# Second layer's query features kept on partitions: features turned by a product instead of transposes, loops written out, VectorE's order respaced

## The chip, the cores and the metric

The program runs on one core of a Trainium2 chip. The metric is the device time of one execution in microseconds; the figure of a kernel is the median of its runs. Engines are named as in the profile: PE (TensorE's matmuls), PEld (its weight loads), DVE (VectorE), ACT (ScalarE), POOL (GpSimd), SP (the queue that issues most DMAs).

## What is computed

An input of 32 x 256 tokens of 128 features passes two layers. The first one adds to x an attention (16 heads of 8, a position table of sines, softmax) and a feed-forward network in which each token goes to one of eight experts. The second one adds a linear attention and a gated network with two shared experts and six routed ones, run twice. The change touches the linear attention of the second layer most:

```python
def favor_features(data, proj):          # data: q or k, proj: 64 x 8
    dn = data / math.sqrt(hd)
    norm_sq = 0.5 * jnp.sum(dn * dn, axis=-1, keepdims=True)
    comb = jnp.einsum('bhnd,md->bhnm', dn, proj) - norm_sq
    comb = comb - jnp.max(comb, axis=-1, keepdims=True)
    return jnp.exp(comb) / math.sqrt(m) + EPS
...
q_p = favor_features(q, projection_matrix)
k_p = favor_features(k, projection_matrix)
kv = jnp.einsum('bhnm,bhnv->bhmv', k_p, v)
out = jnp.einsum('bhnm,bhmv->bhnv', q_p, kv)
out = out / (jnp.einsum('bhnm,bhm->bhn', q_p, k_sum)[..., None] + EPS)
```

The maximum is over the 64 features of one head and token. The product with `kv` contracts over features, so PE wants the queries' features with features on partitions.

## The kernel before

The program is a row of stages. `norm_block` normalises the input in 16 chunks and makes the router's logits. `attention_block` runs the first layer's attention, one of 32 batches per period; woven into its start is the choice of experts (`choice_parts`): softmax, a search in 15 iterations for each expert's limit (DVE counts, PE sums), then the places of the tokens. `expert_block` runs the chosen experts on 23 slot tiles. `second_block` runs the second layer.

Up to the second layer the steady part of each stage is a hardware loop: `over_chunks` (L151), the search (L389 on DVE, L486 on PE), `over_periods` (L533), `over_slot_tiles` (L1137) and SP's own. In the choice, ACT first takes an exponential (L476), then fills buffers with zeros (L929 to L936), then copies weights (L939) and takes the sine of the position table (L943); PE first turns the sines (L987) and then the probabilities (L483), and DVE copies those out (L383) to start the search.

The second layer is already written out: 32 runs (4 token groups of 128 make a run of 512 tokens; 16 groups of them, each run twice), each of eight slots k = 0 to 7. In a slot PE makes for one step x (two shared, six routed) the product `up` (L135 to L137, three products of rounded halves), then side jobs of the attention, then the gate's product, then the down product of an earlier step (L2085, `down_step`), and at k = 3 the biases (L2094). DVE takes gate times hidden (L1715), the silu (L1725 or L1721), the routing weight (L1730), and side jobs written by hand into `slot` (L1822): moments and norm of the next run (in every second run only, a "norm run" below), values, masks, routing, `normalise` of the attention's output (L1782 to L1786) and `feature`. Each engine runs its own instruction list in the order written; semaphores tie them.

The features, per run: four jobs K0, Q0, K1, Q1 (keys, queries; two halves of 128 tokens). PE's `comb` (L1999) writes 128 tokens x 1024 values (16 heads x 64) into the PSUM pair `s_ps_c`; DVE takes the maximum per head (L1750) and subtracts it (L1752); ACT takes the exponential (L1878), and adds a small constant for keys (L1881). The queries' features are then turned by PE in eight transposes (L2010, `turn_q`, at k = 3 and 6) into `s_ps_c` and copied out by ACT with the constant (L1887). A job of `s_ps_c` starts only when the one before it has been read; the order is K0, Q0, K1, TQ0, Q1, TQ1, counted by `c_made` and `c_read`.

Of the kernel before, what the change touches and what calls it, by code (L numbers as in the profile page):

```python
# [146 lines left out]
def over_chunks(eng, first, body, last):  # L147
# [3 lines left out]
    with eng.Fori(0, halves - 1) as i:  # L151
        body(Chunk(i, 0), Chunk(i, 1))
        body(Chunk(i, 1), Chunk(i + 1, 0))
# [4 lines left out]
def norm_block(nc, core, x_dram, pack_dram):  # L158

    with ExitStack() as ctx:  # L160
# [24 lines left out]
        def _(sp):  # L185
# [8 lines left out]
            with sp.Fori(0, TILES // CHUNK // 2 - 1) as i:  # L194
# [112 lines left out]
Parts = collections.namedtuple("Parts", "shift_probs search limit pick place exp_probs sum_counts sum_ties sum_slots slots_ready")  # L307


def choice_parts(nc, core, ctx, held, ps, ps_n, room):  # L310
# [64 lines left out]
    def search(dve):  # L375
# [13 lines left out]
        with dve.Fori(0, STEPS) as i:  # L389
# [88 lines left out]
    def sum_counts(pe):  # L478

        same = field(core, "same_expert")  # L480
# [5 lines left out]
        with pe.Fori(0, STEPS) as i:  # L486
# [24 lines left out]
    return Parts(shift_probs, search, find_limits, pick, place, exp_probs, sum_counts, sum_ties, sum_slots, slots_ready)  # L511
# [9 lines left out]
def over_periods(eng, slot, between):  # L521
# [31 lines left out]
def attention_block(nc, core, slots_in, stack):  # L553
# [10 lines left out]
    with ExitStack() as ctx:  # L564
# [183 lines left out]
        def _(sp):  # L748
# [54 lines left out]
            with sp.Fori(0, BATCH // 2 - 1) as i:  # L803
# [120 lines left out]
        def _(act):  # L924
            choice.exp_probs(act)
            act.wait_ge(nought_ready, 1 + BASE)
# [10 lines left out]
            for u, name in enumerate(("wk", "wq")):  # L937
                for g in range(G):
                    act.activation(wkq[:, u].rearrange("p (j d g) -> p j d g", d=HD, g=G)[:, :, :, g],  # L939
                                   field(core, name)[:, g * P:(g + 1) * P].rearrange("p (j r d) -> p j r d", j=4, r=4)[:, :, 0, :],  # L940
                                   ACT.Copy).then_inc(turned_w, 1)
            act.wait_ge(reduced, 9 + BASE)
            act.activation(pe_t[:, :], ang[:, :], ACT.Sin).then_inc(pe_ready, 1)  # L943
# [40 lines left out]
        def _(pe):  # L984
            pe.wait_ge(pe_ready, 1 + BASE)
# [143 lines left out]
def over_slot_tiles(eng, slot):  # L1129
# [7 lines left out]
    with eng.Fori(0, pairs) as i:  # L1137
# [174 lines left out]
def second_block(nc, core, out_dram, slots_out, wide_dram, kq_dram):  # L1312
# [14 lines left out]
    with ExitStack() as ctx:  # L1327
# [51 lines left out]
        rows = sb("s_rows", [P, 4, 2, 2 * P], F32R)  # L1379
# [45 lines left out]
        read = [sem(f"s_read_{name}") for name in JOBS]  # L1425
        nc.all_engine_barrier()
# [52 lines left out]
        def _(pool):  # L1479
# [60 lines left out]
            def add_rows(r, run=None):  # L1540
# [4 lines left out]
                if run:  # L1545
                    beside_feature(run, 1)
# [12 lines left out]
            def slot(k, prev, run, nxt, far):  # L1559
# [10 lines left out]
                if k == 1 and prev and prev.cyc == 0:  # L1570
                    pool.wait_ge(written, 16 * prev.group - 16 + BASE)
                    carry_wait(core, pool)
                    beside_feature(run, 1)
# [13 lines left out]
                if k == 4 and prev and prev.cyc == 1:  # L1587
                    pool.wait_ge(cur_ready, 4 * prev.b + 4 + BASE)
                    pool.wait_ge(read[OUT], prev.b + 1 + BASE)
                    if run:  # L1590
                        beside_feature(run, 3)
# [684 lines left out]
```

## Time and profile before

| | |
|---|---|
| runs, median (lowest to highest) | 2082.07 us (2081.54 to 2082.41) |
| the profiled execution, its own time | 2083.43 us |
| its span in the trace | 2081.6 us |
| busy PE / DVE / ACT / POOL | 1786.3 / 1749.2 / 1168.7 / 569.4 us |
| norm stage | about 0 to 61 us |
| choice and attention | 61 to 816 us |
| experts | 824 to 932 us |
| second layer | 939 to 2081 us |
| mean granted clock | 0.973 |

The busy shares are averages over four stages with different limits, so a stage has to be read by itself: by the busy time of a stretch of it, and by what each engine does, instruction by instruction, in one period. An operation's duration in the trace is not its price: instructions of one engine overlap at their ends, so the price is the distance from one start to the next.

### The profile page before, as it was taken

What the parts mean: (1) busy time and instruction counts of PE and PEld (TensorE: products, weight loads), DVE (VectorE), ACT (ScalarE), POOL (GpSimd) and SP (SyncE); (2) the same over time, 40 slices, a digit from 0 to 9 for tenths busy, and PEclk for the clock granted to TensorE, in tenths of its full rate; (3) what the DMA queues carried; (4) which work ended last, traced back from release to release, by engine and by line L of the source; (5) the groups of instructions that cost most, each with busy time, mean ns of one, the idle gap of its engine ahead of it and who ended that gap; (6) DMA issues with size and microseconds to landing.
All of it is one profiled execution on the core that took longest, in us unless ns stands there. A gap on an engine that the chain in (4) does not pass through costs nothing.

```text
span 2081.6 us, 42856 instructions
## 1 busy us (share of the span) xinstructions
PE 1786.3 (86%) x12976; PEld 1327.1 (64%) x12976; DVE 1749.2 (84%) x3785; ACT 1168.7 (56%) x1861; POOL 569.4 (27%) x801
## 2 busy tenths in 40 slices
PE   7124999999999995874999999989999999999997
PEld 6112565555555653764777777767777777777775
DVE  6468888888888883444999999999999999999997
ACT  3300555555555553432776766666767676666675
POOL 3100344444444443004022121131221211303210
PEclk9995999999999997996999999999999999999999
DMA  4302333333333321652323332323232323332322
GB/s 159 120 13 68 104 107 108 97 102 108 106 96 103 109 86 31 167 157 53 96 81 104 84 107 78 102 86 99 82 108 84 101 86 94 91 93 87 102 88 67
DMA packets 162664, 198.39 MB, mean 95 GB/s; under 512 B 18704, under 2 KB 105712, under 8 KB 162272
## 3 DMA queue, kind: packets, MB, share of 16 engines
q1 hardware_dynamic: 158368, 188.17, 30.4%
q0 software_dynamic: 4160, 8.53, 1.5%
q8 instruction: 71, 1.16, 0.2%
q14 instruction: 65, 0.53, 0.1%
HBM read 125.15 MB, written 54.53 MB: 86 GB/s over the span
## 4 chain that ended last, share of the span: by engine, by line
DVE 23%; PE 19%; issue 7%; ACT 4%; DMA 1%; POOL 1%; DVEq 0%; SPq 0%; POOLq 0%; ACTq 0%
PE s_ps_d L2085 6%; DVE s_gh L1715 5%; DVE s_gh L1725 4%; DVE s_h L1730 3%; PE s_ps_c L1999 2%; DVE s_fmax L1750 2%; ACT s_h L1867 1%; PE s_ps_u L135 1%; PE s_ps_u L137 1%; PE s_ps_u L136 1%; PE s_ps_n L2031 1%; DVE s_h L1721 1%; PE s_ps_c L1990 1%; DVE s_acc L1735 1%; PE s_ps_d L2094 1%
## 5 line engine op out<-in xcount | busy, mean ns | idle before, releaser
L844 DVE TENSOR_REDUCE a_mx<-a_ps_a 128x2 f32<-128x512 f32 x512 | 328.8, 683 | 65.4 <-PE a_ps_a L1023 61.5
L956 ACT ACTIVATE a_ex<-a_ps_s 128x1024 f32<-128x1024 f32 x256 | 261.9, 1024 | 185.4 <-PE a_ps_s L1044 182.5
L2085 PEld LDWEIGHTS s_ps_d<-pack,s_h 128*128 128x128 f32 x2048 | 255.3, 191 | 100.0 <-DVE s_h L1730 56.4
L2085 PE MATMUL s_ps_d<-pack,s_h 128*128 128x128 f32 x2048 | 281.4, 280 | 36.7 <-DVE s_h L1730 21.9
L1867 ACT ACTIVATE s_h<-s_ps_u,s_half_ub 128x512 f32<-128x512 f32 x256 | 176.1, 688 | 178.2 <-PE s_ps_u L137 178.2
L1872 ACT ACTIVATE s_th<-s_ps_g,s_half_b 128x512 f32<-128x512 f32 x256 | 174.9, 683 | 66.7 <-PE s_ps_g L137 40.4
L1023 PE MATMUL a_ps_a<-a_kz,a_qs 128*128 128x512 f32 x512 | 187.7, 432 | 25.2 <-DVE a_mx L844 8.8
L1715 DVE SCALAR_TENSOR_TENSOR s_gh<-s_ps_g,s_gate_b,s_h 128x512 f32<-128x512 f32 x256 | 190.3, 743 | 1.6 <-ACT s_h L1867 1.2
L1044 PE MATMUL a_ps_s<-a_qm,a_kz 128*128 128x256 f32 x1024 | 191.2, 309 | 0.0
L1059 PE MATMUL a_ps_o<-a_ex,a_vs 128*32 128x256 f32 x2048 | 163.6, 391 | 3.4 <-ACT a_ex L956 1.3
L1750 DVE TENSOR_REDUCE s_fmax<-s_ps_c 128x16 f32<-128x1024 f32 x128 | 155.4, 1214 | 8.3 <-PE s_ps_c L1999 8.3
L1752 DVE TENSOR_TENSOR s_feat<-s_ps_c,s_fmax 128x1024 f32<-128x1024 f32 x128 | 156.7, 1224 | 4.4
L1044 PEld LDWEIGHTS a_ps_s<-a_qm,a_kz 128*128 128x128 f32 x1024 | 142.5, 190 | 18.7 <-issue 15.7
L1725 DVE SCALAR_TENSOR_TENSOR s_gh<-s_th,s_gh 128x512 f32<-128x512 f32 x192 | 142.3, 741 | 6.6
L1730 DVE TENSOR_TENSOR s_h<-s_gh,s_wide_w 128x512 f32<-128x512 f32 x192 | 132.9, 692 | 6.5
L1878 ACT ACTIVATE s_feat<-s_feat 128x1024 f32<-128x1024 f32 x128 | 134.5, 1051 | 0.0
L1023 PEld LDWEIGHTS a_ps_a<-a_kz,a_qs 128*128 128x128 f32 x512 | 89.5, 192 | 58.6 <-ACT a_full L950 19.0
L135 PE MATMUL s_ps_g<-s_x_hi,s_gate_hi 128*128 128x512 f32 x256 | 122.4, 478 | 3.2 <-DVE s_gh L1715 2.9
L135 PE MATMUL s_ps_u<-s_x_hi,s_up_hi 128*128 128x512 f32 x256 | 122.9, 480 | 0.0
L1999 PE MATMUL s_ps_c<-s_stack_p,s_rows 128*128 128x256 f32 x512 | 94.0, 306 | 19.7 <-DMA s_rows<-kq_dram 10.5
L1574 POOL TENSOR_TENSOR s_res<-x,pack 128x512 f32<-128x512 f32 x16 | 17.6, 1097 | 314.5 <-DVE s_fmax L1750 314.5
L137 PE MATMUL s_ps_g<-s_x_lo,s_gate_hi 128*128 128x512 f32 x256 | 101.4, 396 | 0.0
(324 smaller groups left out, 3791.5 us busy)
## 6 DMA issues: line engine op xcount, KB each, us to landing
s_wide_w<-wide_dram SPq DMA_DIRECT2D x192, 256.0 KB, 3.4
s_rows<-kq_dram SPq DMA_DIRECT2D x96, 256.0 KB, 4.0
stack<-a_halves SPq DMA_DIRECT2D x64, 256.0 KB, 2.0
a_kz<-a_ks SPq DMA_DIRECT2D x256, 64.0 KB, 2.1
a_ks<-stack SPq DMA_DIRECT2D x96, 128.0 KB, 2.7
a_qs<-stack SPq DMA_DIRECT2D x96, 128.0 KB, 2.6
kq_dram<-s_kq_hi SPq DMA_DIRECT2D x32, 256.0 KB, 3.6
kq_dram<-s_kq_lo SPq DMA_DIRECT2D x32, 256.0 KB, 3.6
```

Source lines behind the costliest of these rows:

```text
L135: pe.matmul(out, lh, rh, start=start, stop=False)
L844: dve.tensor_reduce(mx[:, r.par, t, 4 * g + 2 * jp:4 * g + 2 * jp + 2], ps_a[place % 2][:, :].rearrange("p (h k) -> p h k", h=2), AX.X, AL ...
L956: act.activation(ex[:, u % 2], ps_s[u % 2][:, :].rearrange("p (j q) -> p j q", j=4), ACT.Exp).then_inc(exped, 1)
L1023: pe.matmul(ps[:, :], qs[:, r.par, g, t * P:(t + 1) * P], kz[:, r.par, g, 2 * jp:2 * jp + 2, :], start=True, stop=True).then_inc(rows_made, 1)
L1044: last = pe.matmul(ps_s[u % 2][:, j * SEQ:(j + 1) * SEQ], kz[:, b.par, g, j, kt * P:(kt + 1) * P], qm[:, g, :], start=True, stop=True)
L1715: dve.scalar_tensor_tensor(gh[:, x % 2], ps_g[x % 2][:, :], gate_b[:, x:x + 1], h[:, x % 2], ALU.add, ALU.mult).then_inc(gh_ready, 1)
L1725: dve.scalar_tensor_tensor(gh[:, x % 2], th[:, x % 2], 1.0, gh[:, x % 2], ALU.add, ALU.mult).then_inc(full_ready, 1)
L1730: dve.tensor_tensor(h2[:, x % 2], gh[:, x % 2], wide_w[:, e % WIDE, :], ALU.mult).then_inc(h2_ready, 1)
L1750: dve.tensor_reduce(fmax[:, i % 2, :], ps, AX.X, ALU.max).then_inc(f_own, 1)
L1867: act.activation(h[:, x % 2], ps_u[:, :], ACT.Identity, bias=half_ub[:, x:x + 1], scale=0.5).then_inc(h_ready, 1)
L1872: act.activation(th[:, x % 2], ps_g[x % 2][:, :], ACT.Tanh, bias=half_b[:, x:x + 1], scale=0.5).then_inc(th_ready, 1)
L2085: last = pe.matmul(ps_d[:, tiles(t)], h2[:, x % 2, tiles(t)], step(x)[4], start=x == 0 and t == 0, stop=x == STEPS - 1 and t == GROUP - 1, ...
```

## The change

1. The queries' features are no longer subtracted on DVE and turned by PE. `comb` and the maximum stay; two small DVE instructions (`lowered`) write minus the maximum as a rounded part and a rest; PE turns these 32 columns (`turn_low`, one product onto 32 partitions), ACT copies them into 32 rows of `rows` that were zero (`low_rows`), and a second product (`comb_q`, eight products of 128 columns) writes the queries' features, maximum subtracted, with features on partitions. ACT's exponential reads that from PSUM, and a second ACT pass adds the constant (`exp_q`).
2. `rows` has two buffers; DVE prepares `stack_q` once; some waits of POOL, SP and PE are set anew.
3. In the choice, ACT copies weights and takes the sine before it fills zeros, and PE turns the probabilities first (`turn_probs`).
4. All hardware loops are written out.
5. DVE's order in a slot of the second layer is respaced, so that an instruction less often follows the one whose result it reads; `normalise` now stands behind the feature of k = 0, the values of k = 5 and the mask of k = 6 stand inside the silu. PE's biases at k = 3 stand behind `up` and `turn_low`.

```diff
-    with eng.Fori(0, (BATCH - 4) // 2) as i:
+    for i in range((BATCH - 4) // 2):
...
             choice.exp_probs(act)
+            for u, name in enumerate(("wk", "wq")):
...
+            act.wait_ge(reduced, 9 + BASE)
+            act.activation(pe_t[:, :], ang[:, :], ACT.Sin).then_inc(pe_ready, 1)
             act.wait_ge(nought_ready, 1 + BASE)
...
         def _(pe):
+            choice.turn_probs(pe)
             pe.wait_ge(pe_ready, 1 + BASE)
...
+            def lowered(r, i):
...
+                dve.tensor_scalar(low[:, 0, :], fmax[:, i % 2, :], -1.0, None, ALU.mult).then_inc(c_read, 1)
+                dve.wait_ge(c_read, CJ * r.b + job + 1 + BASE)
+                dve.scalar_tensor_tensor(low[:, 1, :], fmax[:, i % 2, :], -1.0, low[:, 0, :].bitcast(F32),
+                                         ALU.mult, ALU.subtract).then_inc(low_made, 1)
...
+            def low_rows(r, t):
+                act.wait_ge(low_turned, 2 * r.b + t + 1 + BASE)
+                act.activation(rows[96:P, r.side, :, 1, tiles(t)], ps_c[96:P, 0:P].unsqueeze(1).broadcast_to([32, 4, P]),
+                               ACT.Copy).then_inc(low_in, 1)
...
+                act.activation(qpt[:, :, t, :], ps_c[:, :].rearrange("p (c n) -> p c n", c=C), ACT.Exp).then_inc(c_read, 1)
+                act.wait_ge(c_read, CJ * r.b + job + 1 + BASE)
+                act.activation(qpt[:, :, t, :], qpt[:, :, t, :], ACT.Copy, bias=8 * EPS).then_inc(q_ready, 1)
...
-            def turn_q(r, t, nxt=None):
+            def turn_low(r, t, nxt=None):
                 job = TQ1 if t else TQ0
                 pe.wait_ge(c_read, CJ * r.b + job + BASE)
-                pe.wait_ge(exped, 4 * r.b + 2 + 2 * t + BASE)
+                pe.wait_ge(low_made, 2 * r.b + t + 1 + BASE)
...
-                for c in range(C):
-                    last = pe.transpose(ps_c[:, tiles(c)], feat[:, 1, tiles(c)], ident)
+                pe.matmul(ps_c[96:P, 0:P], low[:, :, :].bitcast(F32).rearrange("p u h -> p (u h)"), ident, start=True,
+                          stop=True).then_inc(low_turned, 1)
+
+            def comb_q(r, t):
+                pe.wait_ge(low_in, 2 * r.b + t + 1 + BASE)
+                for x in range(C):
+                    last = pe.matmul(ps_c[:, tiles(x)], stack_q[:, x, :], rows[:, r.side, x // 2, 1, tiles(t)], start=True, stop=True)
                 last.then_inc(c_made, 1)
```

DVE in slot k = 0 of a run of the second layer, before; `s_h` is the weighted hidden tile that PE's down product waits for, `s_at` the attention's normalised output that PE turns, `s_fmax` and `s_feat` the feature's maximum and the subtracted values:

```order
L1730 TENSOR_TENSOR s_h<-s_gh,s_wide_w 128x512
L1782 TENSOR_SCALAR s_den<-s_ps_m 128x16 x2
L1784 RECIPROCAL s_rec<-s_den 128x32
L1786 TENSOR_TENSOR s_at<-s_ps_m,s_rec 128x128 x2
L1750 TENSOR_REDUCE s_fmax<-s_ps_c 128x16
L1752 TENSOR_TENSOR s_feat<-s_ps_c,s_fmax 128x1024
L1715 SCALAR_TENSOR_TENSOR s_gh<-s_ps_g,s_gate_b,s_h 128x512
```

The same place of DVE after the change, up to the query's feature of k = 1:

```order
L1735 TENSOR_TENSOR s_w<-s_lead,s_chosen 128x4x6
L1825 TENSOR_SCALAR s_den<-s_ps_m 128x16 x2
L1781 TENSOR_REDUCE s_fmax<-s_ps_c 128x16
L1829 RECIPROCAL s_rec<-s_den 128x32
L1796 TENSOR_TENSOR s_feat<-s_ps_c,s_fmax 128x1024
L1834 TENSOR_TENSOR s_at<-s_ps_m,s_rec 128x128 x2
L1741 SCALAR_TENSOR_TENSOR s_gh<-s_ps_g,s_gate_b,s_h 128x512
L1750 SCALAR_TENSOR_TENSOR s_h<-s_th,s_gh 128x512
L1767 TENSOR_TENSOR s_acc<-s_cur,s_ps_d 128x512
L1781 TENSOR_REDUCE s_fmax<-s_ps_c 128x16
L1788 TENSOR_SCALAR s_low<-s_fmax 128x16
L1790 SCALAR_TENSOR_TENSOR s_low<-s_fmax,s_low 128x16
```

`s_at` has moved behind the maximum and the subtraction of the key's feature, and the query's feature ends in two instructions of 16 columns instead of one of 1024.

PE from the end of slot k = 2 to the gate of k = 3, before; `s_wt` carries the routing weights to the biases:

```order
L2085 MATMUL s_ps_d<-pack,s_h 128x128 x4
L2094 MATMUL s_ps_d<-pack,s_wt 128x128 x4
L135 MATMUL s_ps_u<-s_x_hi,s_up_hi 128x512
L136 MATMUL s_ps_u<-s_x_hi,s_up_lo 128x512
L137 MATMUL s_ps_u<-s_x_lo,s_up_hi 128x512
L2010 MATMUL s_ps_c<-pack,s_feat 128x128 x8
L135 MATMUL s_ps_g<-s_x_hi,s_gate_hi 128x512
```

The same place of PE after the change:

```order
L2179 MATMUL s_ps_d<-pack,s_h 128x128 x4
L135 MATMUL s_ps_u<-s_x_hi,s_up_hi 128x512
L136 MATMUL s_ps_u<-s_x_hi,s_up_lo 128x512
L137 MATMUL s_ps_u<-s_x_lo,s_up_hi 128x512
L2098 MATMUL s_ps_c<-pack,s_low 32x128
L2188 MATMUL s_ps_d<-pack,s_wt 128x128 x4
L2104 MATMUL s_ps_c<-s_rows,s_stack_q 128x128 x8
L135 MATMUL s_ps_g<-s_x_hi,s_gate_hi 128x512
```

The biases have moved behind the small product that turns the maximum, and stand between it and the eight products that need what ACT makes of it.

ACT at the start of the choice, before; `a_nought` is the source of the zero fills, `a_ang` the angles of the position table:

```order
L476 ACTIVATE c_work<-c_work 128x512
L929 ACTIVATE a_kz<-a_nought 128x4096 x2
L932 ACTIVATE a_ks<-a_nought 128x2048
L932 ACTIVATE a_qs<-a_nought 128x2048
L934 ACTIVATE a_one_rows<-a_nought 2x1024
L935 ACTIVATE a_mrow<-a_nought 128x1024
L936 ACTIVATE a_vs<-a_nought 128x2048
L939 ACTIVATE a_wkq<-pack 128x32 x8
L943 ACT_TABLE_LOAD
L943 ACTIVATE a_pe_t<-a_ang 128x256
```

The same place of ACT after the change:

```order
L476 ACTIVATE c_work<-c_work 128x512
L931 ACTIVATE a_wkq<-pack 128x32 x8
L935 ACT_TABLE_LOAD
L935 ACTIVATE a_pe_t<-a_ang 128x256
L939 ACTIVATE a_kz<-a_nought 128x4096 x2
L942 ACTIVATE a_ks<-a_nought 128x2048
```

The weight copies and the sine have moved ahead of all zero fills.

## Rows read from the trace of the kernel before

**Rows 1.** A stretch: us, busy us (instructions) per engine, clock, DMA share, GB/s.

```profile
1600.00:2000.00 400.00, 374.47 (x2758) 298.81 (x2757) 386.44 (x745) 272.00 (x481) 94.00 (x102) 1.00 0.32 94
```

**Rows 2.** Timeline, PE, the biases of four runs: start, us, engine, line, operation.

```profile
1570.87 1.15 PE L2094 MATMUL s_ps_d<-pack,s_wt 8*128 8x128 f32 x8
1603.72 1.15 PE L2094 MATMUL s_ps_d<-pack,s_wt 8*128 8x128 f32 x8
1636.60 1.15 PE L2094 MATMUL s_ps_d<-pack,s_wt 8*128 8x128 f32 x8
1672.39 1.15 PE L2094 MATMUL s_ps_d<-pack,s_wt 8*128 8x128 f32 x8
```

**Rows 3.** Timeline, DVE, slot k = 0 of one run.

```profile
1593.26 0.26 DVE L1782 TENSOR_SCALAR s_den<-s_ps_m 128x16 f32<-128x16 f32 x2
...
1593.94 0.49 DVE L1786 TENSOR_TENSOR s_at<-s_ps_m,s_rec 128x128 f32<-128x128 f32 x2
1594.34 1.22 DVE L1750 TENSOR_REDUCE s_fmax<-s_ps_c 128x16 f32<-128x1024 f32 x1
1595.59 1.22 DVE L1752 TENSOR_TENSOR s_feat<-s_ps_c,s_fmax 128x1024 f32<-128x1024 f32 x1
1596.73 0.74 DVE L1715 SCALAR_TENSOR_TENSOR s_gh<-s_ps_g,s_gate_b,s_h 128x512 f32<-128x512 f32 x1
```

**Rows 4.** Timeline, PE, places of one run of the second layer.

```profile
1572.75 1.04 PE L2010 MATMUL s_ps_c<-pack,s_feat 128*128 128x128 f32 x8
1573.54 0.48 PE L135 MATMUL s_ps_g<-s_x_hi,s_gate_hi 128*128 128x512 f32 x1
...
1592.98 0.72 PE L1999 MATMUL s_ps_c<-s_stack_p,s_rows 128*128 128x256 f32 x4
1593.54 0.39 PE L135 MATMUL s_ps_g<-s_x_hi,s_gate_hi 128*128 128x512 f32 x1
...
1594.23 1.05 PE L2085 MATMUL s_ps_d<-pack,s_h 128*128 128x128 f32 x8
1595.04 0.48 PE L135 MATMUL s_ps_u<-s_x_hi,s_up_hi 128*128 128x512 f32 x1
...
1595.82 0.38 PE L2058 MATMUL s_ps_n<-pack,s_at 128*128 128x128 f32 x2
```

**Rows 5.** Timeline, ACT, two operations of one run.

```profile
1596.87 0.57 ACT L1895 ACTIVATE s_wt<-s_ps_m 8x512 f32<-8x512 f32 x1
1597.35 1.04 ACT L1878 ACTIVATE s_feat<-s_feat 128x1024 f32<-128x1024 f32 x1
```

**Rows 6.** Timeline, start of the choice: ACT.

```profile
80.28 0.42 ACT L943 ACTIVATE a_pe_t<-a_ang 128x256 f32<-128x256 f32 x1
```

**Rows 7.** Timeline, the choice: PE's turning of the probabilities.

```profile
81.23 1.06 PE L483 MATMUL a_ps_s<-pack,probs 128*128 128x128 f32 x4
```

**Rows 8.** Timeline, the choice: DVE; the last row is an iteration's first instruction.

```profile
67.24 0.69 DVE L380 TENSOR_TENSOR probs<-c_work,c_row 128x512 f32<-128x512 f32 x1
82.33 0.69 DVE L383 COPY a_ot<-a_ps_s 128x512 f32<-128x512 f32 x1 [14.40 <-PE a_ps_s L483]
...
96.06 0.16 DVE L391 TENSOR_TENSOR c_cand_i<-c_best_i,c_bits_i 128x3 int32<-128x3 int32 x1 [0.49 <-DVE c_bit_f L402]
```

**Rows 9.** Timeline, PE, experts: two tiles' first products; in brackets idle time, releaser.

```profile
866.05 0.60 PE L1227 MATMUL e_ps_t<-pack,e_xs 128*128 128x128 f32 x4
870.88 0.65 PE L1227 MATMUL e_ps_t<-pack,e_xs 128*128 128x128 f32 x4 [0.94 <-DMA e_xs<-slots_in]
```

**Rows 10.** Timeline, DVE, attention: in the loop, and in the written-out tail.

```profile
256.11 0.17 DVE L850 TENSOR_SCALAR a_mx_hi<-a_mx 128x32 fp32r<-128x32 f32 x1
256.40 0.66 DVE L854 COPY a_mrow<-a_mx_hi 128x32 f32<-128x32 f32 x1
...
787.34 0.17 DVE L850 TENSOR_SCALAR a_mx_hi<-a_mx 128x32 fp32r<-128x32 f32 x1
787.55 0.76 DVE L854 COPY a_mrow<-a_mx_hi 128x32 f32<-128x32 f32 x1
```

More of the change, by code:

```diff
@@ L150, in over_chunks @@
     first(Chunk(0, 0))
-    with eng.Fori(0, halves - 1) as i:
+    for i in range(halves - 1):
         body(Chunk(i, 0), Chunk(i, 1))
@@ L193, in _ @@
             load(Chunk(0, 1))
-            with sp.Fori(0, TILES // CHUNK // 2 - 1) as i:
+            for i in range(TILES // CHUNK // 2 - 1):
                 for par in range(2):
@@ L388, in search @@
         dve.wait_ge(vec, c.n + BASE)
-        with dve.Fori(0, STEPS) as i:
+        for i in range(STEPS):
             own = Chain(dve, bits_own, i * 6)
@@ L485, in sum_counts @@
         last.then_inc(turned, 1)
-        with pe.Fori(0, STEPS) as i:
+    def sum_counts(pe):
+        same = field(core, "same_expert")
+        for i in range(STEPS):
             pe.wait_ge(counted, DIGITS * i + DIGITS + BASE)
@@ L802, in _ @@
             prepare(1, 1)
-            with sp.Fori(0, BATCH // 2 - 1) as i:
+            for i in range(BATCH // 2 - 1):
                 for par in range(2):
@@ L1136, in over_slot_tiles @@
     pairs = (SLOT_TILES - 3) // 2
-    with eng.Fori(0, pairs) as i:
+    for i in range(pairs):
         for u in (1, 2):
@@ L1814, in head @@
             def head(r):
+                statistics(r)
                 moments(r)
                 norm(r)
-                values(r)
+                values(r, 0)
+                values(r, 1)
                 lower_rows(r)
                 logits(r)
-                router(r)
+                gate_sum(r)
+                compare_lower(r)
+                compare_upper(r)
+                choose(r)
             def slot(k, prev, run, nxt, far):
-                if k == 7 and nxt:
-                    router(nxt)
@@ L1825, in slot @@
-                if k == 0 and run:
-                    routed(run)
                 r, x = behind(k, 1, prev, run)
                 if r:
-                    silu(r, x)
-                r, x = behind(k, 2, prev, run)
-                if r and x == STEPS - 1:
-                    gather(r)
+                    gated(r, x)
+                if k == 3 and prev:
+                    finish(prev)
+                if k == 5 and nxt:
+                    values(nxt, 0)
+                if k == 7 and nxt:
+                    gate_sum(nxt)
@@ new lines, in slot @@
+                if r:
+                    silu(r, x)
+                if k == 0 and run:
+                    lead_weight(run)
+                if k == 3 and prev:
+                    rms_norm(prev, (0,))
+                if k == 5 and nxt:
+                    values(nxt, 1)
+                if k == 6:
+                    kv_mask(run)
+                if k == 7 and nxt:
+                    compare_lower(nxt)
+                if r and x >= NS:
+                    weigh(r, x)
+                if k == 0 and run:
+                    both_weights(run)
@@ new lines, in slot @@
+                if k == 3 and nxt and nxt.cyc == 0:
+                    norm(nxt)
+                i = {0: 0, 1: 1, 2: 2, 4: 3}.get(k) if run else None
+                if i is not None:
+                    feature_max(run, i)
+                if k == 0 and prev:
+                    inverses(prev)
+                if k == 2 and nxt and nxt.cyc == 0:
+                    moments(nxt)
+                if i in (0, 2):
+                    feature_less(run, i)
+                if i in (1, 3):
+                    lowered(run, i)
@@ L1850, in slot @@
-                if run and k in (0, 1, 2, 4):
-                    feature(run, {0: 0, 1: 1, 2: 2, 4: 3}[k])
             over_runs(dve, head, slot)
@@ L2110, in slot @@
                     down_step(r, x)
-                    if x == NS - 1:
-                        biases(r)
                 if run:
                     up(run, k)
+                if run and k in (3, 6):
+                    turn_low(run, k // 6, nxt if k == 6 else None)
+                if k == 3 and r:
+                    biases(r)
                 if k == 0 and prev:
@@ L2151, in slot @@
                 if run and k in (3, 6):
-                    turn_q(run, k // 6, nxt if k == 6 else None)
+                    comb_q(run, k // 6)
             over_runs(pe, head, slot)
```

181 lines of the change are left out of this document (100 added, 81 removed).

## The prediction

> **What bounds the kernel now.** First the table of stages: the second layer takes 1142 of 2082 us, the attention 755, so a small gain per run of the second layer counts 32 times. Then busy time by stretch: in 400 us of the second layer DVE works 386 and PE 374 [rows 1]. That alone doesn't say which of the two sets the pace, as PE's durations overlap. The timeline does: DVE goes through a run without a gap (its slot k = 0 is an example, [rows 3]), while PE's groups, each at its smallest distance to the next, add up to 29.3 us in the run that goes from 1570.87 to 1603.72, 32.85 us [rows 2]. So PE waits some 3.5 us per run and DVE sets the pace. The next run is as long, 32.88; one with the layer norm takes 35.79 [rows 2], 2.9 more, which is DVE's norm work and shows again that nothing of DVE's is hidden. Then the timeline at the borders of the early stages, for idle time: at the start of the choice DVE stands 14.40 us for the probabilities, which PE turns only behind the sines [rows 6 to 8].
>
> **The change part by part.** The sum is made against the profiled execution's own 2083.43 us; the median of the runs is 1.36 lower, and that is taken off at the end.
>
> *Sines first.* DVE has the probabilities at 67.24 + 0.69 = 67.93 [rows 8]; PE needs 1.1 to turn them (81.23 to DVE's start at 82.33, [rows 7, 8]). With PE's turning ahead of the sines, DVE resumes at about 69.1 instead of 82.33: **-13.2**. The zero fills end some 4 us later; what needs them starts with the attention, after 15 iterations of the search that follow on this same path, so I cost that at nothing. If the cover were gone it would cost those 4.
>
> *Loops written out.* In the search DVE stands 0.49 between iterations, for an instruction of its own [rows 8]; a dependent pair of small instructions elsewhere takes some 0.1 less than that to no wait at all. 15 times between 0 and 0.6: **-6** (0 to -9). In the attention the only trace of the loop that I find is that L854 follows L850 after 0.29 in the loop and 0.21 in the written-out tail [rows 10]; 28 periods with one or two of these on the path give **-4** (0 to -8). In the experts every second tile, the first of the loop's body, finds its input late: 4.83 us from 866.05 to 870.88 with 0.94 of waiting [rows 9]; there are ten such waits of 0.5 to 0.9. SP issues that load behind the branch, so I take most of it: **-7** (-3 to -12). The norm stage is bound by PE's work and gives nothing.
>
> The Trainium skill ("Runtime: NRT & Kernel Launch", Instruction fetch mechanics) says that a taken branch to a target outside the prefetched pages stalls the engine until it is fetched. The pair of rows from the attention shows 0.08 and no such stall, so nothing in the sum is put down to it.
>
> *Features of the second layer, DVE.* Gone are two subtractions per run, each 1.14 to the next independent start (1595.59 to 1596.73, [rows 3]): -2.3. New are two pairs of instructions on 128 x 16; two like them take 0.26 [rows 3], with the wait between them some 0.31: +0.6. The respacing: the subtraction that reads the maximum starts 1.25 after it, while an instruction that reads nothing of the one before starts 1.14 after one of the same length [rows 3]. So a dependent neighbour costs 0.11, and about 13 of them per run are taken apart: -1.4. DVE's list falls from 32.85 to **29.8** us, and to 32.7 with the norm.
>
> The Trainium skill ("VectorE: DVE Perf Modes", The DRAIN you can't avoid) measured that a semaphore between instructions costs nothing extra, as the next one waits for the pipe anyway. By that the respacing is worth 0; the 0.11 of rows 3 speaks against it. It is a rival below.
>
> *Features, PE.* Gone are two groups of eight transposes, 0.79 each (1572.75 to 1573.54, [rows 4]). New are two groups of eight `comb_q` products with 128 columns of rounded data. The trace has none of these. With 256 columns a group of four takes 0.56 (1592.98 to 1593.54), 0.14 each; full-precision products of 128 columns take 0.81 for four (1594.23 to 1595.04), 0.20 each [rows 4]; transposes 0.10. So a group lies between 0.8 and 1.6; I take 1.0, near the rounded products and the transposes, as half the columns should not cost more than the whole. `turn_low` is one product, 0.2. PE's list becomes 29.3 + 2 x (0.2 + 1.0 - 0.8) = **30.1**, above DVE's.
>
> *New waits.* PE and DVE are then nearly even, so an instruction that comes late is felt. (a) `normalise` stands behind the key's maximum and subtraction, 1.25 + 1.14 later. PE's turning of the output (L2058) came at 1595.82, 1.5 after `s_at` was there at 1594.34 [rows 3, 4], so PE now stands about 1.0 in slot k = 1. (b) `turn_low` at k = 3 stood, as `turn_q`, behind the biases, 1.15 long [rows 2], which covered its wait for the subtraction of K1; now it stands ahead: 0.45. (c) values ahead of the silu at k = 5 make DVE wait for PE and then PE for the hidden tile: 0.45. (d) `comb_q` at k = 6 needs ACT's `low_rows`, like an ACT copy of 512 columns, 0.57 [rows 5], plus two handovers, behind cover of about 1.0: 0.3. Together 2.2. These come from laying the new order end to end with the prices above; each could be 0 or half a microsecond more. A plain run: 30.1 + 2.2 = 32.3, and I take 32.6 as DVE adds some of its own waits; before 32.85, so -0.25. A norm run: DVE's 32.7 and 1.3 of those waits in which DVE stands too, 34.0; before 35.75, so -1.75. Mean -1.0, times 32: **-32**.
>
> ACT gains two copies of 0.57 per run and keeps the rest [rows 5]; at 272 of 400 us [rows 1] it has room. `rows` with two buffers lets SP write a run earlier, which nothing waited for. The setup on DVE gets three instructions longer while DVE waits for POOL; at most **+1**.
>
> Sum: -13.2 - 6 - 4 - 7 - 32 + 1 = -61.2, so 2022.2 of profiled time and **2021 us** as a median.
>
> **The rivals.**
> 1. *The waits don't appear.* PE and DVE pass each other and a run takes the longer list: about 31.0 plain and 33.3 with norm, -2.15 per run instead of -1.0. For it: before, DVE ran with no gap at all. Against: four places above in which the order puts a reader in front of its data. 2021 - 37 = **1984**.
> 2. *`comb_q` pays the price of full precision*, 1.6 per group: +0.65 twice per run on PE, the longer list, +42: **2063**. For it: no row has rounded products under 256 columns.
> 3. *The respacing is worth nothing* (the rule above): DVE's list is 31.2; at most 1.4 x 32 = 45, and half of it where PE is the longer one: **2043**.
> 4. *Written-out loops bring nothing*, for the 0.49 and the late loads have other causes: +17, **2038**.
> 5. *Slower: ACT answers late.* `low_rows` stands between two PE groups of the same slot, at k = 3 and k = 6, and PE, with the gate's product and all behind it, stands at `comb_q` until it is done. If ACT is each time inside an operation of 1.04 [rows 5] when `turn_low` ends, a run gets up to 2.1 longer, 67 in all: **2088**. It decides from 61/32 = 1.9 per run on. For it: ACT would be busy over 70% of the run. Against: `low_rows` is ahead of the exponentials in ACT's list.
>
> **How the numbers follow.** Forecast 2021 (2005 to 2038): 0.46. Rival 1: 0.18. Rival 2: 0.13. Rival 3: 0.07. Rival 4: 0.08. Rival 5: 0.08. About 0.2% (4 us) is what a measurement of this kernel can tell from no change. Faster: the forecast and rivals 1 to 4 but for 0.01 of the second's upper end, 0.91. Rival 5 is split: 0.04 within 0.2%, 0.04 above, with that 0.01: slower 0.05. The range has to hold rival 1 (1984 less some 12 for the early stages' best ends) and rival 2 (2063 and a little): 1972 to 2066 leaves out rival 5 and the far ends of 1 to 3.
>
> **What would show it.** In the trace after: DVE's idle of 14.40 at the start of the choice gone; iterations of the search without the 0.49; expert tiles without the wait of every second one; `comb_q` groups at 0.8 to 1.2; PE idle before the turning of `s_at` (about 1.0) and before `turn_low` (0.45); plain runs at 32.6 and norm runs at 34.0. The prediction is wrong in its largest term if PE shows no waits at these places, or if `comb_q` takes 1.6.

## The result, and the profile after

| | before | after |
|---|---|---|
| median (lowest to highest) | 2082.11 us (2081.54 to 2082.41) | 2068.56 us (2066.14 to 2070.46) |
| ratio, 95% interval | | 0.9935, 0.9921 to 0.9949 |
| profiled execution, span | 2083.43, 2081.6 us | 2066.14, 2064.3 us |
| mean granted clock | 0.973 | 0.957 |

Faster by 13.6 us, where 61 were forecast; the time lies above the range. The ledger by stages, from the first or last start of the same instruction in both traces:

| up to | before | after | gained so far | this stage | forecast |
|---|---|---|---|---|---|
| search begins (DVE L383) | 82.33 | 69.58 | 12.8 | -12.8 | -13.2 |
| attention's first product | 145.9 | 126.2 | 19.7 | -6.9 | -6 |
| attention's last product | 803.3 | 777.8 | 25.5 | -5.8 | -4 |
| experts' last product | 930.9 | 900.0 | 30.9 | -5.4 | -7 |
| first biases of the second layer | 986.87 | 957.21 | 29.7 | +1.2 | +1 |
| end | 2081.6 | 2064.3 | 17.3 | **+12.4** | **-32** |

So the early stages gave what was forecast, and the second layer, 44 us worse than forecast, gave over a third of it back. First the timeline of the early stages after (DVE, then PE in the experts), beside [rows 8] and [rows 9]:

```profile
69.58 0.69 DVE L383 COPY a_ot<-a_ps_s 128x512 f32<-128x512 f32 x1 [1.21 <-PE a_ps_s L482]
...
74.20 0.16 DVE L391 TENSOR_TENSOR c_cand_i<-c_best_i,c_bits_i 128x3 int32<-128x3 int32 x1
...
854.70 0.60 PE L1231 MATMUL e_ps_t<-pack,e_xs 128*128 128x128 f32 x4
858.97 0.65 PE L1231 MATMUL e_ps_t<-pack,e_xs 128*128 128x128 f32 x4 [0.49 <-DMA e_xs<-slots_in]
```

DVE waits 1.21 instead of 14.40 us, and an iteration of the search begins without the 0.49. Of the experts' waits for their input a part has stayed, 0.49 in the rows shown.

Two stretches of the second layer after (columns as in [rows 1]):

```profile
1200.00:1600.00 400.00, 378.78 (x2805) 308.84 (x2805) 351.44 (x765) 290.19 (x496) 86.89 (x96) 0.98 0.32 94
1600.00:2000.00 400.00, 375.33 (x2723) 305.90 (x2723) 349.53 (x756) 287.21 (x495) 86.38 (x96) 0.97 0.30 90
```

DVE fell from 386 to 350 of 400 us, and the time didn't follow it. The clock column reads 0.97 and 0.98 where it read 1.00.

PE's biases after, one row per run, beside [rows 2]:

```profile
1130.92 1.15 PE L2188 MATMUL s_ps_d<-pack,s_wt 8*128 8x128 f32 x8
...
1163.99 1.16 PE L2188 MATMUL s_ps_d<-pack,s_wt 8*128 8x128 f32 x8
...
1198.02 1.15 PE L2188 MATMUL s_ps_d<-pack,s_wt 8*128 8x128 f32 x8
...
1234.08 1.15 PE L2188 MATMUL s_ps_d<-pack,s_wt 8*128 8x128 f32 x8
```

The runs take 33.07, 34.03 and 36.06 us; the next one takes 34.11. Before, four such runs took 32.85, 32.88, 35.79 and 35.70. Added up, 137.3 against 137.2: a plain run became 0.2 longer, the norm's work is spread over three runs, and its price is less by 1 us in one and paid again in another. This is one of the shorter groups of four; another takes 140.6 (33.08, 35.61, 37.93 and 34.02), and from the first biases to the last it is 1074.0 us against 1061.9 before. What PE waits for, in the same runs as the rows above:

```profile
1163.66 0.41 PE L2098 MATMUL s_ps_c<-pack,s_low 128*32 128x128 f32 x2 [0.30 <-DVE s_feat L1796]
...
1175.16 1.16 PE L2179 MATMUL s_ps_d<-pack,s_h 128*128 128x128 f32 x8 [0.22 <-DVE s_h L1762]
...
1189.35 0.44 PE L2152 MATMUL s_ps_n<-pack,s_at 128*128 128x128 f32 x2 [0.77 <-DVE s_at L1834]
...
1197.68 0.41 PE L2098 MATMUL s_ps_c<-pack,s_low 128*32 128x128 f32 x2 [1.13 <-DVE s_feat L1796]
```

These are the waits (a) at L2152, (b) at L2098 and (c) at L2179 of the prediction. (b) is 0.30 in a plain run, but 1.13 in the run whose slot k = 2 holds the norm's statistics ahead of K1's maximum. And behind that longest wait PE runs slower. The same four groups, 33 us apart, in PE's timeline (`comb_q` L2104, then the gate):

```profile
1165.08 1.11 PE L2104 MATMUL s_ps_c<-s_rows,s_stack_q 128*128 128x128 f32 x8
1166.02 0.45 PE L135 MATMUL s_ps_g<-s_x_hi,s_gate_hi 128*128 128x512 f32 x1
1166.31 0.39 PE L136 MATMUL s_ps_g<-s_x_hi,s_gate_lo 128*128 128x512 f32 x1
...
1199.10 1.25 PE L2104 MATMUL s_ps_c<-s_rows,s_stack_q 128*128 128x128 f32 x8
1200.14 0.74 PE L135 MATMUL s_ps_g<-s_x_hi,s_gate_hi 128*128 128x512 f32 x1
1200.68 0.63 PE L136 MATMUL s_ps_g<-s_x_hi,s_gate_lo 128*128 128x512 f32 x1
1201.10 0.63 PE L137 MATMUL s_ps_g<-s_x_lo,s_gate_hi 128*128 128x512 f32 x1
```

and the busy table of two equal stretches, one from each run:

```profile
1199.00:1203.50 4.50, 4.50 (x22) 4.09 (x21) 4.19 (x12) 4.41 (x5) 0.45 (x1) 0.62 0.19 64
1165.00:1169.50 4.50, 4.50 (x33) 4.08 (x32) 3.91 (x10) 4.41 (x6) 2.12 (x2) 1.00 0.30 91
```

In the first, at a mean granted clock of 0.62, PE gets 22 instructions done where it does 33 at the full level: for part of that stretch the clock stood at its lower level, 1.2 instead of 2.4 GHz. The Trainium skill ("TensorE: Matmul & The Clock Gate", What's actually happening) says that the clock gate follows how busy PE has been of late; the runs with filled waits below agree. Before the change the same column read 1.00 [rows 1].

### The profile page after: what moved, and what is told of

It reads as the page before. It is cut to its first block, busy times and chain, and to the rows that moved or that the text cites. A ratio compares the mean times of both kernels' runs of the same rounds, so it can differ in the third digit from the quotient of the medians.

```text
span 2064.3 us, 39720 instructions
## 1 busy us (share of the span) xinstructions
PE 1804.7 (87%) x13104; PEld 1363.2 (66%) x13104; DVE 1669.1 (81%) x3851; ACT 1226.6 (59%) x1925; POOL 564.2 (27%) x801
## 4 chain that ended last, share of the span: by engine, by line
PE 29%; DVE 17%; issue 5%; DMA 3%; POOL 1%; SPq 1%; ACT 0%; DVEq 0%; POOLq 0%; ACTq 0%
PE s_ps_d L2179 7%; DVE s_fmax L1781 5%; PE s_ps_c L2104 3%; DVE s_gh L1741 2%; DMA s_rows<-kq_dram 2%; DVE s_feat L1796 2%; DVE s_h L1750 2%; PE s_ps_g L135 2%; PE s_ps_c L2088 2%; PE s_ps_u L135 2%; PE s_ps_u L137 2%; PE s_ps_u L136 2%; PE s_ps_n L2125 2%; DMA kq_dram<-s_kq_hi 2%; PE s_ps_d L2188 1%
## 5 line engine op out<-in xcount | busy, mean ns | idle before, releaser
L2179 PEld LDWEIGHTS s_ps_d<-pack,s_h 128*128 128x128 f32 x2048 | 272.6, 197 | 59.5 <-DVE s_h L1762 26.7
L2179 PE MATMUL s_ps_d<-pack,s_h 128*128 128x128 f32 x2048 | 285.3, 284 | 13.2 <-DVE s_h L1762 10.9
L135 PE MATMUL s_ps_g<-s_x_hi,s_gate_hi 128*128 128x512 f32 x256 | 117.1, 457 | 0.0
L136 PE MATMUL s_ps_g<-s_x_hi,s_gate_lo 128*128 128x512 f32 x256 | 103.6, 405 | 0.0
L137 PE MATMUL s_ps_u<-s_x_lo,s_up_hi 128*128 128x512 f32 x256 | 103.2, 403 | 0.0
L136 PE MATMUL s_ps_u<-s_x_hi,s_up_lo 128*128 128x512 f32 x256 | 102.0, 399 | 0.0
```

Of the source, the lines that this page charges most:

```text
L135: pe.matmul(out, lh, rh, start=start, stop=False)
L136: pe.matmul(out, ll, rh, start=False, stop=False)
L137: return pe.matmul(out, lh, rl, start=False, stop=stop)
L2179: last = pe.matmul(ps_d[:, tiles(t)], h2[:, x % 2, tiles(t)], step(x)[4], start=x == 0 and t == 0, stop=x == STEPS - 1 and t == GROUP - 1, ...
```

## The experiments

**The early part alone.** The sines first and the loops written out, second layer untouched:

```diff
 kernel before
-    with eng.Fori(0, (BATCH - 4) // 2) as i:
+    for i in range((BATCH - 4) // 2):
...
+            choice.turn_probs(pe)
```

> The kernel before with the sines first, the probabilities turned first and all loops written out; the second layer as before. Theory A (the early part gave what was forecast, and the second layer alone gave it back): the first biases of the second layer come 29.7 us earlier in the changed kernel, and the second layer here is as before, so 2082.1 - 29.7 = 2052 us, granted clock at its full level throughout the second layer. Rival B (the written-out stages also disturb the second layer): over 2058 us.

2050.44 us, ratio 0.9850 (0.9834 to 0.9867). The second layer is as it was (plain 32.86, norm 35.7) with the clock at its full level, as theory A has it. The sines alone:

> The kernel before with the sines first and the probabilities turned first, loops and second layer as before. Prediction's term: 13.2 us less, 2069 us. Rival (what waits for the zero fills is late then): 2073 us.

2069.09 us, ratio 0.9934 (0.9918 to 0.9951). So 14 us are the sines' and some 18 the loops'. The rest of the change, which is the second layer's, makes the kernel slower by 18 us (2068.56 against 2050.44).

**The new VectorE order alone**, features as before:

```diff
 the early part, and
-                    silu(r, x)
...
+                    gated(r, x)
...
+                if r:
+                    silu(r, x)
```

> Early part and the new VectorE order, but the queries' features subtracted, turned and copied as before (PE and ACT lists as before). If the spacing of dependent instructions is worth what the trace's 0.11 us each says (1.4 us per run on VectorE, which sets the pace there): 2052 - 45 = 2007 at most, some 2025 with the new waits behind normalise. If spacing is worth nothing, as the skill's measurement on copies has it: 2052 or, with the waits, up to 2070 us.

2051.35 us, 0.9850 (0.9834 to 0.9867): the new order is worth nothing, but not for the reason that the expectation gives. DVE's busy table over two stretches, and some of its instructions:

```profile
1200.00:1600.00 400.00, 372.69 (x2768) 297.59 (x2767) 370.76 (x742) 271.59 (x473) 88.11 (x97) 1.00 0.33 94
1600.00:2000.00 400.00, 371.99 (x2746) 297.72 (x2745) 370.07 (x740) 273.82 (x481) 86.42 (x96) 1.00 0.32 92
```

```profile
1245.45 0.74 DVE L1733 SCALAR_TENSOR_TENSOR s_gh<-s_ps_g,s_gate_b,s_h 128x512 f32<-128x512 f32 x1
1246.11 0.17 DVE L1693 TENSOR_TENSOR s_gb<-s_g,pack 128x24 f32<-128x24 f32 x1
...
1249.71 0.74 DVE L1733 SCALAR_TENSOR_TENSOR s_gh<-s_ps_g,s_gate_b,s_h 128x512 f32<-128x512 f32 x1
1250.49 0.69 DVE L1745 SCALAR_TENSOR_TENSOR s_gh<-s_th,s_gh 128x512 f32<-128x512 f32 x1
...
1253.72 1.22 DVE L1773 TENSOR_REDUCE s_fmax<-s_ps_c 128x16 f32<-128x1024 f32 x1 [1.11 <-PE s_ps_c L2060]
```

From L1733's start to the next start it is 0.66 when the next instruction doesn't read its result, and 0.78 when it does: the 0.11 of the prediction is there. The Trainium skill ("VectorE: DVE Perf Modes", The DRAIN you can't avoid) measured on copies that a semaphore costs nothing extra; these rows show a price. DVE's list is shorter by 4% (370 for 386). DVE then stands idle for PE, 1.11 us for the key's product here. The gain is real on the engine and not on the path.

**The clock.** PE's wait filled with work that nobody reads, first only at the wait of 1.13:

```diff
+                if k == 3 and nxt and nxt.cyc == 0 and run:
+                    after(WT, run.b + 1)
+                    for _ in range(5):
+                        pe.matmul(ps_m[:, :], up_hi[:, 0, :], x_hi[:, run.side, run.cyc, :], start=True, stop=True)
                 if run and k in (3, 6):
                     turn_low(run, k // 6, nxt if k == 6 else None)
```

> The changed kernel with five products of 512 columns (1.15 us, written to a free PSUM bank, read by nobody) just ahead of turn_low at k = 3 of those runs in which PE stands there 1.3 us. The wait stays, PE is active in it. Theory A (the clock falls because PE is idle there): no half stretches, about 2068 - 27 = 2041 us. Rival B (the clock falls for another reason): 2066 to 2070 us, half stretches as before.

2058.86 us, 0.9884 (0.9838 to 0.9930), between the two theories. Its four executions spread as their granted clocks do: 2069.12 at 0.963, 2060.10 at 0.967, 2057.61 at 0.968, 2047.91 at 0.971. Then in the wait for `s_at` at k = 1 too (four products), and one product at k = 3 of the other runs:

> The changed kernel with products that nobody reads in PE's two longest waits of every run (four ahead of the turning of the normalised output at k = 1, one or, in norm runs, five ahead of turn_low at k = 3), so that PE is active where it stands idle otherwise. Theory A (the granted clock falls for PE's idle time in these waits; at the full level the second layer is as long as before the change): no half stretches in the second layer, 2046 to 2052 us. Rival B (the clock falls for another reason): 2060 to 2070 us and half stretches as before.

2050.66 us, 0.9853 (0.9835 to 0.9872). The table over the same stretches as above, in 200 us pieces:

```profile
1200.00:1400.00 200.00, 194.83 (x1441) 157.79 (x1440) 178.36 (x387) 143.72 (x251) 46.84 (x52) 1.00 0.32 96
1400.00:1600.00 200.00, 196.67 (x1461) 160.07 (x1460) 177.75 (x382) 147.35 (x250) 43.51 (x47) 1.00 0.31 91
1600.00:1800.00 200.00, 194.98 (x1442) 157.70 (x1441) 178.57 (x397) 144.98 (x251) 47.99 (x53) 1.00 0.34 97
```

The clock stands at its full level throughout. Work added to PE made the kernel 17.9 us faster. So the clock is shown as the cause of some 18 us, and filling PE's idle time at these two places is what brings it back. Plain runs are still 33.06: at the full clock the new second layer is about as long as the old one (2050.66 against 2050.44 in the first experiment, each within the other's spread).

The length of a single wait doesn't decide it. With the new order alone PE has longer waits than the changed kernel (total, times, longest, from 1200 to 2000), and the clock column above reads 1.00 in the same stretches:

```profile
PE s_ps_d L2146 <- DVE s_h L1754: 20.9, 52, 1.6
PE s_ps_c L2060 <- DMA s_rows<-kq_dram: 12.7, 14, 2.2
```

What else about PE's work and idle time decides was not tried.

**The statistics out of the way of K1**, behind the feature; then also POOL's order mended:

```diff
-                if k == 2 and nxt and nxt.cyc == 0:
-                    statistics(nxt)
...
                 if i in (1, 3):
                     lowered(run, i)
+                if k == 2 and nxt and nxt.cyc == 0:
+                    statistics(nxt)
+                    moments(nxt)
```

> The changed kernel with the four statistics of slot k = 2 moved behind the key's maximum and subtraction. Theory A (PE stands 1.3 us at turn_low because the statistics delay the reading of K1, and the granted clock falls to half after it): the wait falls from 1.13 to about 0.3 in half of the runs (-13 us), the stretches at half the clock in the second layer go (-27 us): about 2030 us. Rival B (the clock falls for the many small waits of a whole run): only the wait goes, 2055 us, and the half stretches stay.

2094.96 us, 1.0062 (1.0045 to 1.0079), slower than the kernel before and outside both theories. Wait table, 1100 to 1700 (total, times, longest):

```profile
DVE s_cur L1774 <- POOL s_rms L1592: 11.2, 8, 1.4
```

POOL computes the norm's inverse deviation ahead of the rms (the scale of the run's output) in its list. With the moments late POOL is late with the rms, DVE with the weighted hidden tile behind it, and PE with the down product, and the clock falls (mean 0.949). With the rms first in POOL's list:

> As the run with the statistics of k = 2 late, which was slower because inverse_std stands ahead of the rms in POOL's list and waited for the later moments, so that VectorE waited for the rms; here POOL makes the rms first. Theory A (the wait at turn_low and the clock behind it): wait at turn_low 0.3 in every run, hardly a half stretch, 2040 us. Rival B (the norm's chain through VectorE, POOL, VectorE and PE's turning is what is late, wherever the statistics stand): 2060 us or more, PE waits at the turning of the normed rows or behind it.

2061.83 us, 0.9903 (0.9886 to 0.9919). The run that took 34.03 takes 33.17, so the wait at `turn_low` went as theory A has it; the norm runs behind it take about 35.3 and 35.1, with the clock low in some. The time is rival B's: what the one run gains the next ones pay.

**The waits (a) and (b) taken away one by one.** `normalise` back ahead of the feature (k = 0):

```diff
+                if k == 0 and prev:
+                    inverses(prev)
+                    normalise(prev)
                 i = {0: 0, 1: 1, 2: 2, 4: 3}.get(k) if run else None
```

> The changed kernel with inverses and normalise back ahead of the feature of slot k = 0. Theory A (PE's list plus its waits is the run; the wait for normalise at k = 1, 0.94 us from one product's end to the next start, is a term of it): the wait goes, 32 x 0.9 = 29 us less, 2040 us, less what the later reading of K0 costs. Rival B (VectorE's order has another chain of the same length behind it): 2062 to 2070 us, the wait shows up at another line.

2066.11 us, 0.9920 (0.9899 to 0.9940); plain runs 33.20. This is rival B's range. The wait is gone from L2152 and stands a little further on, 17 times 0.73 before the down product (1100 to 1700):

```profile
PE s_ps_d L2178 <- DVE s_acc L1767: 12.4, 17, 1.1
```

`turn_low` behind the biases, `comb_q` in the next slot (`if run and k == 4: comb_q(run, 0)` behind the gate, ACT's `exp_q` with it):

> The changed kernel with turn_low behind the biases of k = 3, and comb_q and ACT's exp_q behind the gate of k = 4. Theory A (the wait at turn_low, 0.4 us in plain and 1.3 in norm runs from one product's end, and the clock that falls behind it, are a term of the run): both go, some 0.6 us per run on average and 15 us of clock, 2025 to 2040 us. Rival B (a wait taken away at one place comes back at the next, as with normalise first and with the jobs in another order): 2060 us or more.

2060.20 us, 0.9902 (0.9885 to 0.9918). Again rival B's range. The clock is at 0.969 and the long waits of the norm runs are gone, but plain runs take 33.64: in the chain of waits ACT's exponential now stands before PE's next `comb`. So the gain is the clock's. The first query half finished before the second key half:

```diff
-        K0, Q0, K1, TQ0, Q1, TQ1 = range(CJ)
+        K0, Q0, TQ0, K1, Q1, TQ1 = range(CJ)
```

> The changed kernel with the jobs of the shared PSUM pair in another order: the first query half is finished (turn_low at k = 2, comb_q behind the gate of k = 3) before the second key half K1, whose feature moves from VectorE's slot 2 to its slot 3. Theory A (in the chain of waits VectorE alone carries slots k = 0 to 2, 11.3 us from K0's comb to turn_low, where PE has 8.8 us of work, and PE the rest, so a gain needs work taken out of that stretch): K1's 2.4 us leave it, turn_low no longer waits for it, plain runs 31 to 32 us, and with the shorter waits the clock holds: 2000 to 2035 us. Rival B (the run is set by its engines' waits wherever they stand): 2060 to 2075 us.

2105.56 us, 1.0106 (1.0089 to 1.0123): theory A falls, and the time is above rival B's too. Plain runs take 34.7, norm runs 36 to 38; PE waits for ACT's exponential between the jobs of `s_ps_c` and DVE for POOL's rms in more runs:

```profile
DVE s_cur L1774 <- POOL s_rms L1592: 29.2, 17, 2.1
```

VectorE's order put back, new features kept:

```diff
                     gated(r, x)
+                    silu(r, x)
+                    if x >= NS:
+                        weigh(r, x)
...
+                    denominators(prev)
+                    inverses(prev)
+                    normalise(prev)
```

> The changed kernel's features, but VectorE's order in the slots as before the change (nothing respaced, normalise and values at their old places). VectorE's list is 32.85 - 2.3 + 0.6 = 31.2 us per run. Theory A (the respaced order brings the waits, the features by themselves are a gain): 2050 - 32 x 1 = 2018 to 2040 us. Rival B (the features' new round trip over VectorE, PE and ACT brings them): 2055 to 2070 us.

2082.86 us, 0.9995 (0.9984 to 1.0005): theory A falls, and the time is above rival B's range. Plain runs take 32.95, but with statistics and moments ahead of K1's feature PE waits up to 1.5 at `turn_low` and the clock is at 0.955. The new features need the new order. With it they cost 17 us (2068.56 against 2051.35 for the order alone), and nothing once the waits are filled.

**The restacked rows.** `rows` is filled by way of DRAM (the keys and queries of a run, restacked). Here the features are made from the rows of the run before, so their data is another run's; SP's wait and ACT's copy are set to match:

```diff
-                pe.wait_ge(rows_in, 48 * r.b + 48 + BASE)
+                pe.wait_ge(rows_in, 48 * max(r.b, 1) + BASE)
...
-                    last = pe.matmul(ps_c[:, 4 * M * g:4 * M * g + 4 * M], rows[:, r.side, g, kq, tiles(t)], stack_p[:, :],
+                    last = pe.matmul(ps_c[:, 4 * M * g:4 * M * g + 4 * M], rows[:, before_side(r), g, kq, tiles(t)], stack_p[:, :],
```

> The changed kernel, but the features are made from the rows of the run before, so that PE never waits for the restacked rows' DMAs (the features' data is wrong, all instructions stay). Theory A (with VectorE's list shortened, the round trip of the keys and queries through DRAM is the next thing that is late, in the norm runs above all): the waits of the keys' first comb for the DMA (8.9 us in all) go and half stretches with them, 2045 to 2058 us. Rival B (that wait only covers one that follows): 2064 to 2070 us.

2056.19 us, 0.9864 (0.9847 to 0.9880), inside theory A's range. Plain runs stay at 33.07; in the norm runs PE's wait for the rows is gone. So the round trip through DRAM costs the changed kernel some 12 us. How much of it comes by way of the clock is not shown: the mean clocks of its four executions are 0.958 to 0.962, those of the changed kernel 0.955 to 0.959.

**Is VectorE's list the path at all?** One maximum over 4 of 64 features, first on the kernel with the filled waits, in slot k = 1 and in k = 4:

```diff
-                dve.tensor_reduce(fmax[:, i % 2, :], ps_c[:, :].rearrange("p (h m) -> p h m", m=M), AX.X, ALU.max).then_inc(f_own, 1)
+                dve.tensor_reduce(fmax[:, i % 2, :], ps_c[:, :].rearrange("p (h m) -> p h m", m=M)[:, :, 0:(4 if i == 1 else M)], AX.X, ALU.max).then_inc(f_own, 1)
```

> The kernel with filled waits (2050.7 us), but the maximum of the first query half (slot k = 1) is taken over 4 of the 64 features of a head, about 1.0 us less of VectorE's work (this leaves out part of the maximum). Theory A (VectorE carries the chain in slots k = 0 to 2 alone): 0.8 to 1.0 us per run, 2018 to 2027 us. Rival B (no engine's list but a chain through all engines of nearly equal length sets the run): 2045 to 2052 us.

> As e13, but the maximum of the second query half (slot k = 4) is the short one; the same work less on VectorE, outside the stretch. Theory A: nothing, 2046 to 2053 us. Rival C (VectorE's list sets the run wherever the work stands): the same gain as e13, 2018 to 2027 us.

2041.91 us (0.9803, 0.9786 to 0.9819) and 2043.77 (0.9813, 0.9797 to 0.9830): some 9 and 7 us less than with the waits filled, outside the ranges of all theories. The gain is all in the norm runs and those beside them; plain runs take 33.08 and 33.07. The filling products could hide a gain in plain runs. So without them:

> The changed kernel without filling products, with the maximum of the first query half (slot k = 1) over 4 of 64 features, 1.0 us less for VectorE in the stretch k = 0 to 2 (this leaves out part of the maximum). Read by the plain runs without a half stretch, 33.07 us in the changed kernel. Theory A (VectorE carries the chain there): 32.1 to 32.4 us. Rival B (a chain through all engines of nearly equal length): 32.8 to 33.1 us.

> As e16, but the maximum of the second query half (slot k = 4) is the short one. Theory A: plain runs stay at 33.0 to 33.1 us, as PE carries the chain there. Rival C (VectorE's list sets the run wherever the work stands): 32.1 to 32.4 us, as in e16.

2050.11 us (0.9852, 0.9836 to 0.9869) and 2062.14 (0.9917, 0.9895 to 0.9939). Plain runs take 33.07 in both: a microsecond less on DVE changes nothing there, in neither place, so that the first one's theory A falls and its rival B holds. The shorter maximum at k = 1 takes the run of 34.03 to 33.31, by a shorter wait (b), whose longest falls from 1.1 to 0.4. Last, both edits of k = 0 and 1 at once:

> normalise ahead of the feature of k = 0 (as e5) and the short first query maximum (as e16) together; this leaves out part of the maximum. Theory D (two chains of equal length stand side by side in slots k = 0 to 2: PE's work with its wait for normalise, and VectorE's work): plain runs at the full clock 32.3 to 32.7 us, where each edit alone left 33.07 and 33.2. Rival (a third chain of the same length, elsewhere): 33.0 to 33.2 us.

2050.31 us (0.9847, 0.9831 to 0.9864); plain runs 33.2. Theory D falls as well, and the rival of a third chain holds: with `normalise` first, PE waits for `s_acc` (the run's output, summed) at k = 1, and DVE makes that ahead of the shortened maximum. The late statistics and the filled waits together:

> The changed kernel with the statistics of k = 2 behind the feature, the rms ahead of inverse_std on POOL, and products that nobody reads in PE's waits at k = 1 (four) and k = 3 (one). Theory A (the clock cost 18 us of the changed kernel and the late statistics some 0.1 to 0.5 us per run): 2038 to 2050 us.

2054.10 us (0.9866, 0.9849 to 0.9882), above the range: better than the late statistics alone (2061.83), not better than the filled waits alone (2050.66). The fastest kernel that computes all of it is the early part alone, 2050.44 us; the changed kernel with filled waits is level with it.

## Why the prediction was wrong, step by step

**The early stages: right.** Forecast -29.2 with the setup, the trace shows -29.7, the run without the rest -31.7. The search gave 0.46 per iteration, the attention 5.8 instead of 4 and the experts 5.4 instead of 7; that the sum came out so near is in part these two errors cancelling.

**VectorE's list: right in size.** From the first biases to the last, 31 runs, DVE is busy 1025.2 us before and 939.8 after: 2.8 less per run, where 3.05 was forecast (32.85 to 29.8). That the respacing is worth nothing (rival 3) is refuted for the engine and true for the time.

**PE's list: nearly.** `comb_q` takes 0.94 per group (1165.08 to 1166.02), not 1.0, so the rival of full-precision price is out; `turn_low` takes 0.33, not 0.2; 30.3 instead of 30.1.

**The new waits: the first step that failed.** The prediction put (a) at 1.0, (b) at 0.45, (c) at 0.45 and (d) at 0.3. A plain run shows 0.94, 0.39, 0.38 and nothing, from the end of one product's price to the next start. But a plain run is 33.07, so 2.8 over PE's list, not 2.2: about 1.1 us lies in handovers of 0.1 to 0.3 that no row calls a wait. "I take 32.6" was 0.5 low. The other error is "34.0" for a norm run and nothing for its neighbour. The prediction kept (b) at one size for all runs. Where the statistics stand ahead of K1's maximum it is 1.13 in the row, 1.2 by the measure of the 0.39. It knew both the order of DVE and that `turn_low` had lost the biases' cover, and didn't put the two together. At the full clock (filled waits) four runs take 33.07 + 34.02 + 35.5 + 34.1 = 136.7 against 137.2 before: -0.1 per run, where -1.0 was forecast. That is some 28 us of the 44: 15 for the plain price (0.47 in each of 32 runs), 13 for the norm's, which adds 4.4 to four plain runs where 2.8 was forecast.

**The clock: not in the prediction at all**, the second step that failed, 18 us by the filled waits. Every rival priced a wait at its own length. Here PE at half its clock for some microseconds follows the wait of 1.13 (the rows at 1199.10 above).

**Rival 1 and what bounds a run.** The prediction took the longer of two lists over a whole run (30.1 and 29.8) and added waits. The chain of waits of the changed kernel shows why the sum of a list doesn't set the pace; within a group each piece starts when the one above ends:

```profile
1440.12 0.41 PE s_ps_c L2098 x2
...
1462.27 0.49 PE s_ps_c L2088 x4
1462.76 0.02 issue
1462.78 1.23 DVE s_fmax L1781
...
1472.88 1.21 DVE s_feat L1796
1474.09 0.04 issue
1474.13 0.41 PE s_ps_c L2098 x2
```

From `turn_low` at k = 3 to K0's `comb` at k = 0 it runs on PE (with one detour over DVE at k = 5, for values and silu), from there to `turn_low` of the next run on DVE: K0's maximum and subtraction, `normalise`, Q0's maximum, K1's. Before, DVE's list alone was the run. Now the run passes from one engine to the other, and lists of equal length don't run side by side. By this chain a maximum shortened at k = 1 should have made plain runs shorter, and they stayed at 33.07. The chain of a plain run, first of the changed kernel, then with the shortened maximum, shows why:

```profile
1155.73 0.47 DVE s_at L1834 x2
1156.20 0.67 DVE s_gh L1741
...
1161.13 1.23 DVE s_fmax L1781
```

```profile
1151.93 0.49 DVE s_at L1834 x2
1152.41 0.04 issue
1152.46 0.44 PE s_ps_n L2152 x2
...
1156.80 0.49 PE s_ps_c L2088 x4
1157.29 0.02 issue
1157.32 1.24 DVE s_fmax L1781
```

Between `normalise` (`s_at`) and K1's maximum two chains stand side by side: one on DVE, over Q0's maximum, and one on PE, from the turning of `s_at` to K1's `comb`. The first takes 4.93 us (1156.20 to 1161.13), the second 4.90 (1152.42 to 1157.32), so shortening one alone gives nothing. Moving `normalise` ahead as well meets a third one, over `s_acc`. What the first two share, K0's own feature, was not shortened in any run, and what that would give stays open.

## What to carry to other kernels

Work taken off the engine that sets the pace is worth at most the distance to the next chain through all engines, and that chain may be no distance away (4.93 and 4.90 us here); look for it run by run in the chain of waits, not in sums of lists. Price each moved instruction in the run in which its neighbours are longest, not in the plain one. And a wait of the matmul engine may cost more than its length, or not: look at the granted clock of the stretch behind it.

## What the runs showed of the hardware

The granted clock can fall within a stretch in which PE is busy 94% of the time (375 of 400 us at 0.97) and no wait is much over 1.1 us; the early part alone keeps it with PE just as busy (375 of 400 at 1.00), and the new order alone keeps it with waits of up to 2.2 us (372 of 400 at 1.00). Adding products that nobody reads in two of PE's waits brought it back in every stretch shown, and the kernel's time with it, from 2068.56 to 2050.66 us.

A VectorE instruction that reads the result of the one before it starts later than one that doesn't: 0.78 against 0.66 us behind the same instruction of 128x512.
